# Early loads for the attention and the last stage, a softmax divided before its transposition, split maxima

## What was changed

Constants of the attention (masks, rows of ones) are loaded by ScalarE's DMA queue at the start of `prepare`, and its first group's q, k and v at the end of ScalarE's work there. In `attend` the reduction over two full banks is split in two, each of which frees its bank, and the order of all engines is new. In `layers` the probabilities are divided by ScalarE before they are turned (`scale_p`); the widened divisors, their transposition (`turn_d`), its copy and the division behind it are gone; the orders are new. The constants and the first chunk of `combine` are loaded at the end of `layers`; `combine` has six input buffers instead of two, fetches four chunks ahead, takes four consecutive rows to a partition, has two PSUM buffers for its sums, and adds x on GpSimd.

```diff
+def load_group(eng, G, early, parts_v, v_v):
...
+                    eng.dma_start(dst[row:row + A_HD, v, :, cols].bitcast(F32),
+                                  parts_v[s, f, :, hg + o, :, b, cols]).then_inc(early["loaded"][v][h].sem, 16)
+    eng.dma_start(early["v_in"][:, v], v_v[:, b, hg]).then_inc(early["v_loaded"][v].sem, 16)
...
 # prepare, ScalarE
+            act.wait_ge(ones_set, 1)
+            for i in range(8):
+                mask_rows(i)
+                one_row(i)
             act.wait_ge(w_split, 5)
...
             staggered(act, NCHUNK, lambda n, u: None, first, second)
+            for u in range(2):
+                for t in (v_stored[u], parts_stored[u]):
+                    act.wait_ge(t.sem, t.at_turn(CPB - 2 + u, u))
+            load_group(act, 0, early, *group_views(qk_d, v_d))
...
 # attend, VectorE
-                if banks[1] == banks[0] + 1:
-                    r = dve.tensor_reduce(mx[:, pr, :, t, kc], ring[:, banks[0]:banks[1] + 1, 0:w], AX.X, ALU.max)
+                if w < CHUNK and banks[1] == banks[0] + 1:
+                    dve.tensor_reduce(mx[:, pr, :, t, kc], ring[:, banks[0]:banks[1] + 1, 0:w], AX.X, ALU.max)\
+                       .then_inc(mm_used.sem, 2)
                 else:
                     for f in range(2):
-                        r = dve.tensor_reduce(mx[:, pr, f:f + 1, t, kc], ring[:, banks[f], 0:w], AX.X, ALU.max)
-                r.then_inc(mm_used.sem, 1)
+                        dve.tensor_reduce(mx[:, pr, f:f + 1, t, kc], ring[:, banks[f], 0:w], AX.X, ALU.max)\
+                           .then_inc(mm_used.sem, 1)
...
 # layers, ScalarE
-            def keep_d(B, l, b, T, more):
...
-                act.activation(rows_den[:, :], ptp, ACT.Copy).then_inc(S["rd_ready"].sem, 1)
+            def scale_p(B, l, b, i, more):
+                n = len(key_tiles(i // PAIRS)[0]) * P
+                wait(act, "rden_ready", B, i + 1)
+                p_ = probabilities(i)[1]
+                for h in range(2):
+                    e = act.activation(p_[:, h, 0:n], p_[:, h, 0:n], ACT.Copy, scale=rden[:, i % 3, h:h + 1])
+                e.then_inc(S["np_ready"].sem, 1)
...
 # layers, VectorE
-                dve.reciprocal(rden[:, :], den[:, T % 2]).then_inc(S["rden_ready"].sem, 1)
-
-            def divide(B, l, b, T, more):
...
-                dve.tensor_tensor(out=o_div[:, :], in0=otp, in1=rows_den[:, :], op=ALU.mult)\
-                   .then_inc(S["od_ready"].sem, 1)
+            def divisors(B, l, b, i, more):
+                T, p = divmod(i, PAIRS)
+                wait(dve, "np_ready", B, i - 2)
+                wait(dve, "exp_done", B, i + 1)
+                dve.reciprocal(rden[:, i % 3], den[:, T % 2, 2 * p:2 * p + 2]).then_inc(S["rden_ready"].sem, 1)
...
 # layers, TensorE
-                wait(pe, "exp_done", B, i + 1)
+                wait(pe, "pts_ready", B, i)
+                if p == 0 and T % TPC == LAG % TPC:
+                    wait(pe, "x2_ready", B, (T - LAG) // TPC)
+                wait(pe, "np_ready", B, i + 1)
...
-            def turn_d(B, l, b, T, more):
...
-                    mm = pe.transpose(ptp[:, p * P:(p + 1) * P], wide_den[:, p * P:(p + 1) * P], ident[:, :])
-                mm.then_inc(S["rd_done"].sem, 1)
...
 # layers, SyncE
+            def combined(B, l, b, c, more):
...
+                wait(sp, "x1_ready", B, (CPB - 1) * KT)
+                sp.wait_ge(x_stored.sem, x_stored.at(B, 16 * (CPB - 2)))
+                for dst, src, t in first_loads:
+                    sp.dma_start(dst, src).then_inc(t, 16)
...
 # combine
+        NS = 6
+        AHEAD = 4
...
+        def _(pool):
+            for n in range(NCHUNK):
+                pool.wait_ge(y2_ready, n + 1)
+                pool.wait_ge(x_loaded[n % NS], 16 * (n // NS + 1))
+                pool.tensor_tensor(out=y[:, n % 4], in0=y[:, n % 4], in1=x_in[n % NS], op=ALU.add)\
+                    .then_inc(y_ready, 1)
```

More of the change, by code:

```diff
@@ L120, in tally @@
             return Tally(ctx.enter_context(nc.semaphore("p_" + name)), per, spare)
-        ident = sb("ident", [P, P])
+        ident, stage, masks, ks = (early[n] for n in ("ident", "stage", "masks", "ks"))
+        ones = sb("ones", [1, SEQ])
         w_raw = sb("w_raw", [P, KT, 3 * DIM])
@@ L292, in _ @@
             staggered(dve, NCHUNK, norm, first, second)
+            dve.wait_ge(stage_in, 16 * 8)
+            dve.tensor_copy(masks[:, :, :, :], stage[:, :, :, :]).then_inc(w_split, 1)
+            dve.wait_ge(w_split, 7)
         @block.tensor
@@ L355, in attend @@
         KEEP_AT = 3
-        ident = sb("ident", [P, P])
-        stage = sb("stage", [P, 2, 2, P])
-        masks = sb("masks", [P, 2, 2, P], BF16)
+        ident, masks, qs, ks, v_in = (early[n] for n in ("ident", "masks", "qs", "ks", "v_in"))
+        loaded, v_loaded = early["loaded"], early["v_loaded"]
         w_raws = sb("w_raws", [P, 2, SEQ])
@@ L970, in layers @@
         den = sb("den", [P, 2, HEADS])
[L971 to L974 removed]
+        rden = sb("rden", [P, 3, 2])
         PT = 4
@@ new lines, in around @@
+                do("exps", 16 * c)
+                do("high_k", 4 * c + 1)
+                do("keep_p", 16 * c - 1)
+                do("scale_p", 16 * c)
+                do("high_o", 4 * c - 1)
+                do("exps", 16 * c + 1)
+                do("keep_v", 4 * c + 2)
+                do("square", 8 * c + 6)
+                do("scale_p", 16 * c + 1)
+                do("keep_p", 16 * c)
+                do("exps", 16 * c + 2)
+                do("high_q", 4 * c + 2)
+                do("keep_p", 16 * c + 1)
@@ new lines, in around @@
+                do("square", 8 * c + 7)
+                do("exps", 16 * c + 3)
+                do("scale_p", 16 * c + 2)
+                do("scale_p", 16 * c + 3)
+                do("high_k", 4 * c + 2)
+                do("exps", 16 * c + 4)
+                do("keep_p", 16 * c + 2)
+                do("exps", 16 * c + 5)
+                do("squares", c - 1)
+                do("keep_p", 16 * c + 3)
+                do("scale_p", 16 * c + 4)
+                do("load", c + 1)
+                do("exps", 16 * c + 6)
@@ new lines, in around @@
+                do("keep_p", 16 * c + 4)
+                do("scale_p", 16 * c + 5)
+                do("keep_v", 4 * c + 3)
+                do("scale_p", 16 * c + 6)
+                do("high", 2 * c - 2)
+                do("high", 2 * c - 1)
+                do("keep_p", 16 * c + 5)
+                do("square", 8 * c + 8)
+                do("exps", 16 * c + 7)
+                do("gelu", 6 * c - 6)
+                do("high_o", 4 * c)
+                do("high_q", 4 * c + 3)
+                do("gelu", 6 * c - 5)
@@ new lines, in around @@
+                do("gelu", 6 * c - 2)
+                do("square", 8 * c + 11)
+                do("gelu", 6 * c - 1)
+                do("high_u", 6 * c - 2)
+                do("high_u", 6 * c - 1)
+                do("exps", 16 * c + 8)
+                do("exps", 16 * c + 9)
+                do("scale_p", 16 * c + 8)
+                do("keep_v", 4 * c + 4)
+                do("scale_p", 16 * c + 9)
+                do("keep_p", 16 * c + 8)
+                do("high_q", 4 * c + 4)
+                do("exps", 16 * c + 10)
@@ L1621, in around @@
-                do("rotated", 8 * c + 25)
-                do("low_u", 6 * c + 8)
-                do("rotate", 8 * c + 26)
+                do("rotate", 8 * c - 2)
+                do("divisors", 16 * c - 12)
+                do("rotated", 8 * c - 2)
+                do("maxima", 16 * c - 10)
+                do("divisors", 16 * c - 11)
+                do("normalise", 8 * c - 1)
+                do("variance", c - 2)
+                do("divisors", 16 * c - 10)
+                do("maxima", 16 * c - 9)
@@ new lines, in around @@
+                do("scale", 2 * c - 4)
+                do("scale", 2 * c - 3)
+                do("low", 2 * c - 4)
+                do("low", 2 * c - 3)
+                do("rotate", 8 * c - 1)
+                do("divisors", 16 * c - 9)
+                do("sums", 8 * c)
+                do("normalise", 8 * c)
+                do("gated", 6 * c - 12)
+                do("low_o", 4 * c - 4)
+                do("rotated", 8 * c - 1)
+                do("low_u", 6 * c - 12)
+                do("sums", 8 * c + 1)
@@ new lines, in around @@
+                do("rotate", 8 * c)
+                do("low_q", 4 * c - 1)
+                do("gated", 6 * c - 11)
+                do("low_o", 4 * c - 3)
+                do("normalise", 8 * c + 1)
+                do("rotated", 8 * c)
+                do("low_u", 6 * c - 11)
+                do("gated", 6 * c - 10)
+                do("sums", 8 * c + 2)
+                do("rotate", 8 * c + 1)
+                do("gated", 6 * c - 9)
+                do("low_u", 6 * c - 10)
+                do("low_u", 6 * c - 9)
@@ new lines, in around @@
+                do("rotated", 8 * c + 1)
```

(147 more changed lines are left out.)

815 lines of the change are left out of this document (300 added, 515 removed).

## The computation

```python
def reference(x, ...):
    xn = layernorm(x)
    s = attn(xn)               # causal softmax attention, 16 heads of 16, scale 1/4, then @ Wo.T + bo
    g = silu(ffn(xn))          # two layers, each:
    return x + s * g

def layer(x):                  # one of the two layers of ffn
    h = shift_token(x)
    q, k, v = split(h @ wqkv)  # 8 heads of 64; q, k l2-normalised, scaled, rotated
    x = x + local_attention(q, k, v) @ wo      # own tile of 128 keys and the one before, softmax
    h = norm(shift_token(x)) @ w1 + b1
    return x + (a * gelu(gate)) @ w2 + b2      # a, gate = split(h), width 682
```

## The kernel as it stood

| | before |
| --- | --- |
| median of 3 runs, us | 4646.29 |
| profiled execution, its own time, us | 4647.18 |
| span of its trace, us | 4645.2 |
| TensorE busy, us (share) | 4369.1 (94%) |
| VectorE busy, us (share) | 3573.4 (77%) |
| ScalarE busy, us (share) | 2972.8 (64%) |
| GpSimd busy, us (share) | 1393.7 (30%) |
| granted TensorE clock, mean | 0.968 |

### One profiled run, no edit

The page is one execution under the profiler, slowest core; times in us unless marked ns, Lnnn a source line. Parts: engine busy times, 40 slices in busy tenths (PEclk is TensorE's granted clock), DMA queues, the critical chain, the costliest instruction groups (busy, mean ns, idle before and its releaser), DMA issues. The chain is left out here.

```text
span 4645.2 us, 91631 instructions
## 1 busy us (share of the span) xinstructions
PE 4369.1 (94%) x31896; PEld 2946.2 (63%) x31896; DVE 3573.4 (77%) x7559; ACT 2972.8 (64%) x6873; POOL 1393.7 (30%) x1940
## 2 busy tenths in 40 slices
PE   8699999999999999599999999999999999999977
PEld 7534444443444443388888788877888887877857
DVE  7588888888888886477777777777777777777836
ACT  2157777777777778366666666665666666666632
POOL 3112222222222122333343433333333433333300
PEclk9779999999999999799999999999999999999988
DMA  8823344333333330200000000010100000000008
GB/s 297 262 42 58 66 93 82 62 63 54 62 69 66 73 71 16 79 15 24 19 24 19 24 19 24 19 46 20 67 24 19 24 19 24 19 24 15 19 14 289
DMA packets 196608, 270.02 MB, mean 58 GB/s; under 512 B 79056, under 2 KB 130128, under 8 KB 195408
## 3 DMA queue, kind: packets, MB, share of 16 engines
q1 hardware_dynamic: 196176, 264.40, 22.1%
HBM read 158.38 MB, written 105.38 MB: 57 GB/s over the span
## 5 line engine op out<-in xcount | busy, mean ns | idle before, releaser
L727 ACT ACTIVATE a_pt<-a_ring 128x512 f32<-128x512 f32 (+3 forms) x2560 | 1172.4, 544 | 372.3 <-PE a_ring L851 355.7
L778 DVE TENSOR_REDUCE a_mx<-a_ring 128x2 f32<-128x1024 f32 (+3 forms) x1096 | 1134.1, 1064 | 214.3 <-PE a_ring L865 115.5
L851 PE MATMUL a_ring<-a_qs,a_ks 49*128 49x512 f32 (+3 forms) x2560 | 562.9, 445 | 69.6 <-DVE a_mx L778 31.3
L1144 POOL TENSOR_TENSOR l_rn<-l_ssm,l_half 128x8 f32<-128x8 f32 x256 | 419.2, 1638 | 650.6 <-DVE l_ssm L1397 650.6
L889 PE MATMUL a_ot<-a_pt,a_vt 128*32 128x512 f32 (+3 forms) x5120 | 608.8, 555 | 2.0 <-ACT a_os L733 1.5
L865 PE MATMUL a_ring<-a_ks,a_qs 48*128 48x512 f32 (+3 forms) x2560 | 554.8, 427 | 54.4 <-DMA a_ks<-qk_d 34.9
L1243 ACT ACTIVATE l_pr<-l_pr,l_negm 128x256 f32<-128x256 f32 (+1 forms) x1024 | 503.2, 497 | 116.3 <-DVE l_negm L1449 115.8
L851 PEld LDWEIGHTS a_ring<-a_qs,a_ks 49*128 49x128 f32 x2560 | 249.8, 187 | 441.1 <-ACT a_pt L727 252.0
L666 POOL TENSOR_TENSOR a_gate<-a_gate 128x1 f32<-128x1 f32 x512 | 98.9, 193 | 1251.5 <-ACT a_pt L727 1237.6
L865 PEld LDWEIGHTS a_ring<-a_ks,a_qs 48*128 48x128 f32 x2560 | 258.3, 193 | 330.0 <-ACT a_pt L727 140.6
L1151 POOL TENSOR_TENSOR l_work<-l_work,l_rot 128x512 f32<-128x512 f32 x256 | 340.1, 1334 | 392.7 <-DVE l_work L1405 392.7
(11 more groups left out here) (167 smaller groups left out, 9089.1 us busy)
## 6 DMA issues: line engine op xcount, KB each, us to landing
qk_d<-p_parts SPq DMA_DIRECT2D x16, 2048.0 KB, 9.9
a_qs<-qk_d SPq DMA_DIRECT2D x192, 128.0 KB, 6.9
a_ks<-qk_d SPq DMA_DIRECT2D x192, 128.0 KB, 9.3
l_rot<-rot_s SPq DMA_DIRECT2D x32, 512.0 KB, 3.9
x_d<-l_dx SPq DMA_DIRECT2D x32, 512.0 KB, 2.7
l_xt<-x_d SPq DMA_DIRECT2D x24, 513.0 KB, 4.9
p_x_in<-x SPq DMA_DIRECT2D x16, 512.0 KB, 8.4
x_d<-p_xt SPq DMA_DIRECT2D x16, 512.0 KB, 4.7
```

What stands on the lines that cost most here:

```text
L727: act.activation(pt[:, (g * STEPS + s) % NPT, 2 * piece + f, q0:CHUNK], bank("step", g, k, f)[:, q0:CHUNK], ACT.Exp).then_inc(exp_done.sem, 1)
L778: r = dve.tensor_reduce(mx[:, pr, :, t, kc], ring[:, banks[0]:banks[1] + 1, 0:w], AX.X, ALU.max)
L851: pe.matmul(bank("step", g, k, f)[:, q0:CHUNK], ks[rows, g % NSLOT, piece, kt * P:(kt + 1) * P], qs[rows, g % NSLOT, piece, c * CHUNK + q0 ...
L1144: pool.tensor_tensor(out=rn[:, a * HEADS:(a + 1) * HEADS], in0=ssm[:, a * HEADS:(a + 1) * HEADS], in1=half[:, 0:HEADS], op=ALU.pow).then_i ...
```

## A guess before measuring

Four successive stages set the end, each saving counting by itself, with TensorE bounding the layers. The terms 65 + 15 + 0 + 12 + 18 = 110 us gave 4536 us, range 4480 to 4600 us.

## Measured

Change in run time: -2.7%.

The changed kernel takes 4523.14 us (median of 4 runs, 4509.24 to 4530.94) against 4646.33 us for the kernel before on the same chip: a ratio of 0.973, 95% interval 0.9705 to 0.9755, some 123 us less. The forecast was 4536 us.

What follows compares the result with a forecast made beforehand.

Steps and rivals of the forecast that it cites:

- nothing either way: Attention: VectorE's added work against a bank free sooner and a new order on TensorE; counted as 0 us.
- 146 ns for each pair of split maxima: Attention: two reductions of 684 ns replace one of 1,222 ns, adding 55 us in 800; VectorE from about 86% to 92%.
- the chance of a loss: Longer softmax chain stalls TensorE some 0.3 us at each of 512 head pairs, ending about 4690 us; chance of slower 0.06.
- 65 of 80 us in the layers: Layers: removing the widened divisors' transposes frees about 80 us of TensorE; 65 counted, as scores to transposed probabilities takes longer.
- the price of a transpose: Layers: transposes of the widened divisors took 79.2 us for 504, about 80 us for all 512.
- the price of the longer way: Layers: a reciprocal and a scaling lengthen the way from scores to transposed probabilities; 15 us allowed.
- The gap before the attention: Between preparation and attention: TensorE idles at least 20 us for constants and first group; issuing them earlier saves 15 us.
- The gap before the last stage: Before the last stage: TensorE stands for over 10 us, which early loads mostly remove; 12 us saved.
- the last stage 17.2 us: Last stage: about 115 us falls to about 97 us with four chunks fetched ahead; 18 us saved.

## Looking back

### Why the total was right and two of its terms were not

Of the 116 us between the two traces (123 between the medians) the attention gave 41 us, the layers 35, and the places where one stage hands over to the next, with the last stage, 43 (16.1 + 9.4 + 17.2); the preparation got 3 us longer. The forecast of 110 us less was near, but two errors in it, of 41 and 30 us, went opposite ways: that the sum came out is in part luck.

*The step that failed first: "nothing either way" in the attention.* The forecast saw that VectorE gets more work, 146 ns for each pair of split maxima, and that a bank comes free sooner, and let the two cancel. They don't, for two reasons. The price was too high: the forecast's 55 us in 800 come to some 112 us for the 768 splits of the whole attention, but VectorE's busy time there rose only from 1378 to 1407 us, for the most part since two reductions in a row overlap (626 ns of busy time each, where one takes 683). VectorE had that much room; it went from 86% to 89% busy between 600 and 1400 us, not to 92%. And TensorE's waits were for banks. The longest group of them over the whole attention, before (211 to 1869 us) and after (197 to 1815 us; waiting line, what it waited for, us in total, times, longest):

```profile
PE a_ring L851 <- DVE a_mx L778: 31.3, 118, 0.5
```

```profile
PE a_ring L860 <- DVE a_mx L789: 19.1, 73, 0.4
```

All listed waits for banks there fell from 69 to 42 us, 27 of the 41 us. The split alone, in the old order, shortened the attention from 1658.6 to 1639.4 us with VectorE's busy time up from 1378 to 1410 us. The new order alone, with the maxima merged, made it 1796.0 us, with 131 us of such waits: it is made for banks that come free one by one. Together they gave 1617.5 us. The split is worth 19 us in the old order and 178 us in the new one, so neither it nor the order has a price of its own, and the chance of a loss was real: with merged maxima the new order makes the whole kernel slower than before (4701 us, ratio 1.012).

Part of that loss goes with the clock. Nine traces have the same attention, and its length there goes with the time that it spent at the lower of TensorE's two levels (1.2 and 2.4 GHz; granted clock 0.50 and 1.00): 1595.9 us with 85 us at the lower one, 1604.1 with 107, 1617.5 with 143, 1621.9 with 156. A straight line, 1562.7 us + 0.38 us for each us at the lower level, fits all nine within 1 us. By it the new attention would take 1615 us with the 138 us at the lower level that the old one had, so the gain at equal clock is 43 us. As an estimate, with the line carried far beyond its nine traces, 67 of the 178 us that merged maxima cost in the new order go with the clock (175 us more at the lower level) and some 112 us with the waits (89 us more of listed ones) and what follows from them. The Trainium skill, in "TensorE: Matmul & The Clock Gate", section "Terms", puts the penalty at the lower level's time times the share of clock that is missing, which would be 0.5 us for each us. These traces show 0.38.

*The step that was mis-sized: 65 of 80 us in the layers.* The mechanism held, the size did not, in two places. First, the price of a transpose. The forecast took 157 ns each, busy time divided by count. But the matmuls overlap: in 13 chunks of the trace before, 208 of these transposes took 26.7 us from the start of one to the start of the next instruction, 128 ns each, 66 us for all 512. With the scaling thinned to one column the layers took 2566.0 us, 65.7 us less than before. That is the same number, but not a proof of it: that kernel has the new orders too, and none of the divisors' widening, copy and division. Three quarters of the transposes, taken away from the kernel before with the rest of the divisors' way left in place, gave 20 us instead of 49. Second, the price of the longer way: the forecast allowed 15 us, and the scaling at full width costs 31 us against one of a single column (2596.6 against 2566.0). The Trainium skill, in "Perfetto Trace Analysis", section "Identifying the Most-Contended Engine", says that TensorE's busy share is no good measure of how near it is to its limit. The trace agrees: TensorE was 797 of 800 us busy, and still the removed transposes gave 20 us instead of 49.

Why a scaling can cost although ScalarE is at 79%: the mean hides where the softmax stands. A chunk of 78 us in the trace after, in windows of 10 us (PE, PEld, DVE, ACT, POOL busy):

```profile
3418.00:3428.00 10.00, 9.81 (x74) 7.62 (x76) 8.89 (x35) 9.98 (x29) 2.09 (x2) 1.00 0.15 56
3428.00:3438.00 10.00, 10.00 (x102) 8.25 (x99) 6.71 (x30) 10.00 (x32) 5.02 (x4) 1.00 0.00 0
...
3468.00:3478.00 10.00, 10.00 (x71) 8.19 (x71) 6.75 (x14) 5.09 (x10) 2.92 (x2) 1.00 0.00 0
3478.00:3488.00 10.00, 10.00 (x45) 8.10 (x44) 7.68 (x13) 4.34 (x8) 4.79 (x3) 1.00 0.01 2
```

ScalarE has no pause in the first 20 us and is half idle later, when the feed-forward part runs. The timeline of that stretch, one pair of heads:

```profile
3429.72 0.17 DVE L1475 RECIPROCAL l_rden<-l_den 128x2 f32<-128x2 f32 x1
...
3429.97 0.92 ACT L1262 ACTIVATE l_pr<-l_pr,l_rden 128x256 f32<-128x256 f32 x2
3430.77 0.61 ACT L1254 ACTIVATE l_pts<-l_banks 128x512 f32<-128x512 f32 x1
...
3431.64 0.60 PE L1737 MATMUL l_banks<-e_ident,l_pr 128*128 128x128 f32 x4
...
3432.46 0.17 DVE L1475 RECIPROCAL l_rden<-l_den 128x2 f32<-128x2 f32 x1 [0.71 <-ACT l_pr L1246]
```

From one pair's reciprocal to the next are 2.74 us, and ScalarE is busy through all of them. Two readings of the 31 us were open: that ScalarE's time in this stretch is the cost, or that the probabilities come to TensorE later. With a scaling that releases TensorE after 0.29 us, and copies behind it that keep ScalarE at 0.79 us for each pair (0.89 in the changed kernel), the layers were as short as with nearly no scaling, 2565.8 us, and TensorE's waits for scaled probabilities fell from 19.6 to 4.0 us. That points to the delay on the way from Exp to transpose. It does not prove it: ScalarE had 0.10 us less to do for a pair, 51 us over 512 pairs, and the same 20 us of a chunk were still 98% full. That the way counts by itself is seen with one head's scaling on GpSimd: ScalarE had less to do, TensorE waited 37.7 us for GpSimd's probabilities, and the layers became 24 us longer. The scaling on VectorE made them 106 us longer, in an order made for ScalarE. Whether another order would let one of them win was not tried.

*The steps that held.* TensorE stood still between the stages while constants and first loads came in, and the forecast took most of that away. The gap before the attention lost 16.1 us (15 forecast). With the first group's load alone put back behind the preparation the gap was 21.7 us: so about 11 us came by the constants, and the rest, 4.7 us here and 1 to 6 by the spread of the other traces, by the load. The gap before the last stage lost 9.4 us (12 forecast), the last stage 17.2 us (18 forecast; by the spread of the other traces 11 to 21). In the last stage the loads were most of it by the waits in the traces: TensorE waited 14.5 us for loads of the layers' result inside the stage before, and 1.9 after. Late loads do cost the stage: fetching two chunks ahead instead of four makes it 167.0 us instead of 95.1, with 59.6 us of TensorE's time in such waits. Rows laid in runs of 4 KB instead of 1 KB are worth 3 to 4 of its 17 us. What the second PSUM buffer and the addition on GpSimd give was not measured by itself.

### What to carry to other kernels

Price an instruction that is to be removed from an engine that seems full, or added to one, by the distance from its start to the next start, not by its duration, and look for what else stands on the same way: the engine's busy share says neither. Price a new operation in a dependent chain by where the chain is dense, not by the engine's mean over the stage. When a hand-made order changes together with the size of the pieces that free a buffer, neither part has a price of its own, and only the four combinations show what each does. To tell an engine's time from a delay, keep the engine's time fully the same: a test that frees more of it than the amount in question leaves the question open.

### What the runs showed of the hardware that was not expected

The same attention took 1595.9 to 1621.9 us in nine traces, the longer the more time TensorE's granted clock was at the lower level (85 to 156 us). The runs of the changed kernel go the same way, from 4509.24 us at a mean granted clock of 0.975 to 4530.94 at 0.970; where in the kernel they lost it, only the last one's trace shows. And waits for a bank of at most 1 us each went with more than their sum: 89 us more of listed waits over the attention with a stage 178 us longer, at a mean granted clock of 0.91 instead of 0.96. Two VectorE reductions in a row overlap: 683 ns each, 626 ns of busy time.
